# Cross attention and expert layer on eight cores: part of the score shifts moves from TensorE to VectorE, and low halves of weights move from VectorE to GpSimd

### What is the reference?

```python
# per batch: 512 tokens, 1024 context rows, 16 query heads, 4 key/value heads of 128
kv_in = concatenate([context_hidden, draft_hidden], axis=1)     # 1536 keys
scores = einsum('bhqd,bhkd->bhqk', rope(q), rope(k)) * SCALE
probs = softmax(scores, axis=-1)
attn = einsum('bhqk,bhkd->bhqd', probs, v)
x = x + attn.reshape(b, 512, 16 * 128) @ Wo.T
xt = layernorm(x)
shared = silu(xt @ sw1.T) * (xt @ sw3.T) @ sw2.T               # the shared weights
x = x + shared + routed_experts(xt)                             # top 2 of 8
```

### What does the change do?

In 26 of the 48 steps (`VEC_STEPS`) the shift matmul is left out. VectorE adds the negative maxima to the scores in their PSUM bank before ScalarE reads them. To have them as a full tile, TensorE makes one spread tile for each group (`spread_maxima`), and ScalarE copies it to SBUF. The low halves of the 11 pieces of the shared weights are subtracted by GpSimd, behind its `pl` of the same step, and no longer by VectorE.

```diff
+VEC_SHIFT = ((5, 6, 7, 11), (4, 5, 6, 7, 8, 11), (4, 5, 6, 7, 8, 11), (2, 3, 4, 5, 6, 7, 8, 9, 10, 11))
+VEC_STEPS = tuple(g * KT + kt for g in range(KVH) for kt in VEC_SHIFT[g])
+MAX_SPREAD = 10
...
+        lowered_by = [oraw] + [kv_plain[:, 0, g % 2 * 512:(g % 2 + 1) * 512] for g in range(1, KVH)]
...
-                    pe.matmul(ps_s[s % RING], kh[:, g, keys], q[:, g, 1], start=False, stop=False)
+                    mm = pe.matmul(ps_s[s % RING], kh[:, g, keys], q[:, g, 1], start=False, stop=s in VEC_STEPS)
+                    if s in VEC_STEPS:
+                        mm.then_inc(s_mm, 1)
 
                 def shift(s):
 
                     g = s // KT
+                    if s in VEC_STEPS:
+                        return
                     pe.wait_ge(diagm_done, g + 1)
                     pe.matmul(ps_s[s % RING], minus[:, :], diagm[:, g % 2], start=False, stop=True).then_inc(s_mm, 1)
+
+                def spread_maxima(g):
+
+                    pe.wait_ge(diagm_done, g + 1)
+                    if g == 0:
+                        pe.wait_ge(v_low, KT)
+                    elif g == 1:
+                        pe.wait_ge(max_copied, 1)
+                    else:
+                        pe.wait_ge(x_added, REP * (g - 1))
+                    pe.matmul(ps_gr, minus[:, :], diagm[:, g % 2], start=True, stop=True).then_inc(max_spread, 1)
...
+                    if g < KVH - 1:
+                        pe.wait_ge(max_copied, g + 2)
...
                     values(s)
+                    if s == 1:
+                        spread_maxima(0)
+                    elif kt == MAX_SPREAD and g + 1 < KVH:
+                        spread_maxima(g + 1)
...
-                    act.wait_ge(s_mm, s + 1)
+                    if s in VEC_STEPS:
+                        act.wait_ge(lowered, VEC_STEPS.index(s) + 1)
+                    else:
+                        act.wait_ge(s_mm, s + 1)
...
+                    if s == 2 or (kt == KT - 1 and g + 1 < KVH):
+                        spread = 0 if s == 2 else g + 1
+                        act.wait_ge(max_spread, spread + 1)
+                        if spread == 1:
+
+                            act.wait_ge(s_mm, KT)
+                        copy(lowered_by[spread], ps_gr).then_inc(max_copied, 1)
...
+                    if (g, kt) in SW_AT:
+                        n = SW_AT[g, kt]
+                        plain, high, low = sw_piece(n)
+                        pool.wait_ge(sw_high_done, SW_ORDER.index(n) + 1)
+                        pool.tensor_tensor(low, plain, high.bitcast(F32), ALU.subtract).then_inc(sw_low_done, 1)
...
+                    if s + 2 in VEC_STEPS:
+                        dve.wait_ge(s_mm, s + 3)
+                        dve.wait_ge(max_copied, (s + 2) // KT + 1)
+                        dve.tensor_tensor(ps_s[(s + 2) % RING], ps_s[(s + 2) % RING], lowered_by[(s + 2) // KT], ALU.add)\
+                            .then_inc(lowered, 1)
...
-                    if (g, kt) in SW_AT:
-                        n = SW_AT[g, kt]
-                        plain, high, low = sw_piece(n)
-                        dve.wait_ge(sw_high_done, SW_ORDER.index(n) + 1)
-                        dve.tensor_tensor(low, plain, high.bitcast(F32), ALU.subtract).then_inc(sw_low_done, 1)
```

More of the change, by code:

```diff
@@ L80 @@
 OUT_AT = 3
+VEC_SHIFT = ((5, 6, 7, 11), (4, 5, 6, 7, 8, 11), (4, 5, 6, 7, 8, 11), (2, 3, 4, 5, 6, 7, 8, 9, 10, 11))
+VEC_STEPS = tuple(g * KT + kt for g in range(KVH) for kt in VEC_SHIFT[g])
+MAX_SPREAD = 10
+assert min(VEC_SHIFT[0]) >= 5 and all(min(v) >= 2 for v in VEC_SHIFT)
 HALVES = tuple(slice(j * D // 2, (j + 1) * D // 2) for j in range(2))
@@ L322, in build @@
         part_sums = sem("part_sums")
+        max_spread, max_copied, lowered = sem("max_spread"), sem("max_copied"), sem("lowered")
         sw_high_done, sw_low_done = sem("sw_high_done"), sem("sw_low_done")
```

### What did one profiled run look like?

How to read it: one execution, slowest core, us unless ns; L and a number is a source line. 1 busy time by engine, 2 the same in 40 slices (tenths; PEclk the granted TensorE clock), 3 DMA queues, 4 the chain that set the end, 5 groups by cost and what they waited for, 6 DMA issues and landing times.

```text
span 257.0 us, 3887 instructions; the slowest of 8 cores (252.0 to 257.0 us)
## 1 busy us (share of the span) xinstructions
PE 240.2 (93%) x1236; PEld 191.2 (74%) x1240; DVE 178.0 (69%) x285; ACT 144.4 (56%) x407; POOL 150.6 (59%) x159
## 2 busy tenths in 40 slices
PE   6499989986998999998999999999999999999995
PEld 4278778865886888886888877887687678587883
DVE  1579879756639886677776678997798672655743
ACT  4359656575574968627565553854378554345220
POOL 1069999956768999605867745677557956010000
PEclk9679999999899999999999999999999999999999
DMA  6999235044000000006999600409998899400001
GB/s 166 175 347 257 85 68 179 0 87 160 1 0 3 0 0 0 4 0 193 193 210 244 225 0 4 163 0 159 158 164 237 146 149 173 86 0 3 0 3 41
DMA packets 8451, 26.22 MB, mean 102 GB/s; under 512 B 1392, under 2 KB 2032, under 8 KB 6768
## 3 DMA queue, kind: packets, MB, share of 16 engines
q0 software_dynamic: 1152, 9.44, 22.2%
q1 hardware_dynamic: 7280, 16.54, 21.6%
HBM read 35.15 MB, written 0.26 MB: 138 GB/s over the span
## 4 chain that ended last, share of the span: by engine, by line
PE 70%; POOL 11%; DMA 6%; DVE 4%; issue 3%; ACT 3%; SPq 1%; DVEq 0%; POOLq 0%; ACTq 0%
PE banks L460 5%; PE banks L466 5%; PE banks L469 5%; PE banks L573 4%; PE banks L700 4%; PE banks L528 4%; PE banks L549 4%; PE banks L550 4%; PE banks L548 4%; PE banks L571 4%; PE banks L602 4%; PE banks L570 4%; PE banks L556 4%; DMA kv_plain<-in_wk 3%; DMA work_plain<-in_x 3%
## 5 line engine op out<-in xcount | busy, mean ns | idle before, releaser
L1049 POOL TENSOR_TENSOR work<-work_plain,work 128x512 fp32r<-128x512 f32 x48 | 63.1, 1320 | 33.6 <-ACT work L905 27.4
L902 ACT ACTIVATE work_plain<-banks 128x512 f32<-128x512 f32 x48 | 28.8, 600 | 36.5 <-PE banks L556 33.9
L1172 DVE TENSOR_REDUCE mx<-banks 128x1 f32<-128x512 f32 (+1 forms) x48 | 31.7, 686 | 17.6 <-PE banks L528 17.6
L460 PE MATMUL banks<-work 128*128 128x512 f32 x108 | 31.0, 408 | 1.1 <-ACT work L777 1.1
L466 PE MATMUL banks<-work 128*128 128x512 f32 x108 | 29.4, 392 | 0.0
L469 PE MATMUL banks<-work 128*128 128x512 f32 x108 | 29.2, 390 | 0.0
L905 ACT ACTIVATE work<-banks 128x512 fp32r<-128x512 f32 x48 | 28.7, 598 | 0.0
L992 POOL TENSOR_TENSOR work_plain<-work_plain 128x512 f32<-128x512 f32 x16 | 24.2, 1515 | 3.3 <-ACT work_plain L838 1.5
L1242 DVE TENSOR_TENSOR banks<-banks,work_plain 128x512 f32<-128x512 f32 x35 | 24.1, 687 | 0.8 <-ACT work_plain L902 0.6
L460 PEld LDWEIGHTS banks<-work 128*128 128x128 f32 x108 | 20.4, 196 | 5.0 <-issue 1.3
L466 PEld LDWEIGHTS banks<-work 128*128 128x128 f32 x108 | 20.6, 191 | 4.6
(11 more groups left out here) (154 smaller groups left out, 525.6 us busy)
## 6 DMA issues: line engine op xcount, KB each, us to landing
kv<-in_wexp POOLq DMA_DIRECT2D x6, 1152.0 KB, 19.3
kv_plain<-in_wq SPq DMA_DIRECT2D x4, 1024.0 KB, 7.9
work_plain<-in_wo SPq DMA_DIRECT2D x4, 1024.0 KB, 9.9
work<-in_wexp POOLq DMA_DIRECT2D x2, 1152.0 KB, 23.2
q_plain<-in_ctxt SPq DMA_DIRECT2D x8, 256.0 KB, 3.8
work_plain<-in_sw SPq DMA_DIRECT2D x1, 1536.0 KB, 28.0
kv_plain<-in_wk SPq DMA_DIRECT2D x4, 256.0 KB, 4.9
kv_plain<-in_wv SPq DMA_DIRECT2D x4, 256.0 KB, 8.5
```

Of the source, the lines that this page charges most:

```text
L460: pe.matmul(ps, high[:, c], weights[:, 0, c], start=(c == 0), stop=False)
L902: act.activation(p[:, s % RING], ps_s[s % RING], ACT.Exp, scale=SCALE).then_inc(p_done, 1)
L1049: pool.tensor_tensor(pl[:, s % RING], p[:, s % RING], ph[:, s % RING].bitcast(F32), ALU.subtract)\
L1172: dve.tensor_reduce(mx[:, g % 2, heads[0]:heads[1], c:c + 1].rearrange("p h a -> p (h a)"), ps_m[max_bank(j)][:, 0:count * n].rearrange("p ...
```

### How fast was the old version?

| what | value |
|---|---|
| median of 3 runs (lowest to highest) | 260.17 us (259.83 to 262.14) |
| the profiled execution | 258.78 us, span 257.0 us on the slowest core |
| span of the 8 cores | 252.0 to 257.0 us |
| TensorE matmuls busy | 240.2 us (93%) |
| VectorE busy | 178.0 us (69%) |
| GpSimd busy | 150.6 us (59%) |
| ScalarE busy | 144.4 us (56%) |
| chain that ended last | TensorE 70%, GpSimd 11%, DMA 6%, VectorE 4%, ScalarE 3% |

### What did the forecast say?

The prediction took TensorE to set the time in the attention steps; it summed -5.1 + 1.4 + 2 + 1.1 to -2.6 us, less about 1.5 us of further loss, leaving about -1: 259.2 us, range 256.8 to 262.3.

### Did it help?

Run time went up by 2.5%.

The kernel after takes 266.23 us (median of 4 runs, 264.64 to 266.63) against 260.0 us before (258.09 to 262.14): the ratio is 1.025, with a 95% interval of 1.018 to 1.033. It became slower by about 6.2 us, where 259.2 us was forecast. The profiled execution took 265.91 us, with spans of 257.9 to 264.1 us over the cores.

A forecast was written before the change was run, and what follows sets the result against it.

The forecast's parts named there:

- inside the chain from scores to values: In the attention steps, VectorE's 26 additions replacing shift matmuls take about 0.69 us each, between scores and values.
- VectorE's queueing: In the middle steps VectorE, 6 to 8 tenths busy before, was to queue for 0.5 us more.
- The slower way out: GpSimd's 3.4 us excess in the last group paid in full, VectorE's queue also holding up output projections: 263 us.
- GpSimd's excess in the last group: Steps 1 to 7 need 16.4 us of GpSimd against about 13 us of TensorE; 2 us taken back.
- The matmuls removed: On TensorE, 26 shift matmuls go and four spreads come: 22 x 0.232 = 5.1 us less, all on the path.
- Plain steps of the last group: About six steps without output projection gain nothing, their cycle staying 1.6 us a step: 1.4 us back.
- +1.1: Loss entered for GpSimd pieces outrunning slack about 0.6 us each at groups 1 and 2's ends, and VectorE queueing 0.5 us.
- 1.5 us more for copies and queues: Further loss assumed from three copies of maxima and colliding queues, about 1.5 us, leaving about -1 us.

### Why was the prediction wrong?

1. **What bounds the kernel.** TensorE was named as the limit of the attention steps, and that was right for the kernel before, where its chain share is 70% and its waits there were under 2 us.

2. **The missed step, and the main cause: the queue of VectorE.** The prediction put the additions of the lowering "inside the chain from scores to values" and gave VectorE's queueing 0.5 us. It looked at how much VectorE has to do, and never at what the lowering stands in front of. In the steps with a projection the changed kernel has the lowering ahead of the addition of the projected head; eight projections (three in group 1, three in group 2, two in group 3) wait for an addition that stands behind one. The lowering waits for scores that TensorE issues after the projection; the next projection waits for the head's addition. So projection, scores, lowering and addition became one loop across two engines, of 3.3 us a step where TensorE alone needed 2.5 to 2.95. TensorE waited 5.3 us at the eight projections, and VectorE was not overfull, since it sat idle ahead of the lowerings in this loop (1.37 and 0.77 us in two steps running). With the two instructions exchanged in VectorE's order and nothing else, the kernel took 260.1 us in place of 266.2 us, and its ratio to the kernel before went from 1.025 to 1.002: this order is 6.1 us of the 6.2 us lost. The Trainium skill says in "PSUM — Partial Sum Buffer", section "Engine vs sequencer instructions", that the queues of ScalarE, VectorE and GpSimd are strict FIFO. The trace agrees: a head projected from 153.10 us on was complete at about 154.2 us, and its addition began at 155.54, while VectorE idled at the lowering ahead of it until 154.93.

3. **The slower way out.** The prediction gave as the strongest way to the other side GpSimd's excess in the last group together with VectorE's queue holding up the projections, at 263 us. Its second half names the place where the time went, but as a full queue and not as a loop. Its 263 us is 3 us above the kernel before for both causes together; the loop alone cost 6.1.

4. **The matmuls removed.** It counted 22 x 0.232 = 5.1 us, "all of it on the path". They do leave TensorE, but the path does not get shorter by all of that. With the head additions ahead of the lowerings, and the weights' low halves back on VectorE, the kernel took 259.0 us, a ratio to before of 0.9995. Three groups gained 1.2 us together, where 16 shifts less and four spreads more are 12 matmuls, or 2.8 us. Why the other 1.6 us did not come was not tried, but the trace of that kernel shows where they went. In groups 1 and 2 the second projection still starts 0.3 us late, behind VectorE's addition of the first head, and the step is 0.4 us longer than the matmuls taken off it would make it. Around the ends of these groups 0.3 and 0.5 us are lost, where the last values matmul came late behind a `pl` that took 1.77 and 1.62 us beside a low half of weights on VectorE (the median is 1.29). The last group lost 1.2 us.

5. **Plain steps of the last group.** The prediction said that a lowered step without a projection is set by the chain of scores, VectorE, ScalarE and GpSimd, 1.6 us a step, and so gains nothing. The group gained less than nothing, but not by such a chain in every step. With the order mended, plain lowered steps without a wait took 1.40 and 1.50 us, against 1.60 to 1.63 before, so they did save; two waits of TensorE cost more, 1.03 us for a `pl` and 0.69 us for a running sum on VectorE that stands behind a lowering in VectorE's order. When TensorE took seven of the last group's shifts back, both waits went and the group became shorter, from 23.3 to 22.1 us, although TensorE has 1.6 us more to do. That kernel took 258.5 us against 260.1 us of the kernel before (ratio 0.993, interval 0.989 to 0.997). How much of the loss was the longer chain and how much VectorE's queue, no run separates.

6. **GpSimd.** The prediction took back 2 us for it in the last group and about 0.6 us at the end of each of the two groups before. Moving the low halves alone made the kernel before 262.2 us, 2.6 us slower (ratio 1.012), with group lengths up by 0.6, 0.9 and 1.2 us. So the last group was over-sized (1.2 us and not 2), and the two others nearly right. But such a cost is not a constant to be added. Taking the same pieces off GpSimd again saved 0.65 us in the changed kernel, where the runs overlap, and 1.1 us where the head additions came first; by the lengths of the groups it was about 1 us in both. Two reasons fit, and neither was tried alone: a wait for GpSimd costs nothing where another engine is waited for anyway, and back on VectorE the pieces lengthen some of GpSimd's own instructions (1.6 to 1.8 us in place of 1.29).

7. **The sum.** The prediction's terms were -5.1, +1.4, +2 and +1.1 us, and it wrote -2.6 for them; they add up to -0.6. With its 1.5 us more for copies and queues, which was not worked out from any row, its own terms give 0.9 us slower, about 261.1 us, and not the forecast of 259.2 us. Without the loop the kernel took 260.1 us, which can't be told from the kernel before (ratio 1.002, interval 0.999 to 1.006). That this lies near the forecast is in part luck, since the slip hid 2 us. Even the right sum is 5 us short of the 266.2 us measured, and the missing term is the loop of point 2.

### What carries over to other kernels?

When an instruction is put into the stream of a helper engine, look at what stands behind it, not only at its cost: if it waits for something that the main engine issues later than the thing its successor would free, the two engines are tied into a loop. Draw each wait from its producer's place in its own order; an engine that is idle before the new instruction, and holds up another behind it, is the sign in a profile. A matmul taken off TensorE is worth its pitch (0.23 us here) only where TensorE is still the limit afterwards; where the 0.7 us addition that replaces it makes TensorE wait, it can cost more than it brings, as it did in the last group. And add up the terms of a forecast once more before trusting it.

### What was not expected of the hardware?

One instruction on VectorE took nearly twice as long when GpSimd had begun one first. The low half of a 128x512 piece, with both inputs in SBUF, took 1.24 us in the kernel before, where a GpSimd instruction had begun 0.6 us ahead of it:

```profile
167.21 1.30 POOL L1049 TENSOR_TENSOR work<-work_plain,work 128x512 fp32r<-128x512 f32 x1 [0.33 <-ACT work L905]
```

```profile
167.82 1.24 DVE L1255 TENSOR_TENSOR work<-work_plain,work 128x512 fp32r<-128x512 f32 x1
```

It ended at 169.06 us, 0.55 us after GpSimd's. At 210.37 us of the same trace, with no GpSimd instruction beside it, the same operation took 0.68 us. In the kernel with the head additions ahead of the lowerings and the low halves on VectorE it began first at 210.33 us, and took 0.68 us; there it was GpSimd's instruction, begun 0.08 us later, that took 1.72 us, where the median of its kind is 1.29. The Trainium skill, "SBUF — State Buffer", section "Who interferes with whom", says that a VectorE `tensor_tensor` with both inputs in SBUF contends with GpSimd's reads. These rows agree. The lowering, which has one input in PSUM, took 0.68 to 0.70 us in all 26 steps of the changed kernel, with or without GpSimd beside it.
